# Attention weights split into f16 halves in SBUF and turned by DMA transposes, in place of f32 TensorE transposes evacuated from PSUM

## What was changed

VectorE copies the finished f32 tile p to one f16 buffer p_hi, and subtracts p_hi from p into p_lo, which lies over the first half of the same score buffer. SyncE then turns both with DMA transposes, SBUF to SBUF, into pT_hi and pT_lo. The TensorE transposes, ScalarE's hi_pT and VectorE's lo_pT are gone. There is one p_hi for all tiles, so the split of a tile waits until the high half of the tile before has landed; a score buffer is free for tile t + 4 when the low half of tile t has landed. The stores and loads share SyncE's queue with the 16 transposes of a batch. The scratch output of the dot products (dots_out) moves from SBUF into the half of the PSUM tensor that is no longer used.

```diff
-        dots_out = sb("dots_out", [P, 2, C], F32)
+        p_hi = sb("p_hi", [P, N], F16)
+        dots_out = tr_ps[:, 1, 0:2 * C].rearrange("p (i c) -> p i c", i=2)
+        def p_lo(t):
+            return score[:, t % RING, 0:N // 2].bitcast(F16)
 ...
 # SyncE
+            def transpose_p(b, s, t):
+                k = t // TK
+                cols = slice((t % TK) * P, (t % TK + 1) * P)
+                if t % TK == 0:
+                    wait_first(sp, v_done, GROUPS * (b - 1) + CT * (k + 1))
+                wait_first(sp, p_hi_made, NT * b + t + 1)
+                sp.dma_start_transpose(pT_hi[:, k, :, cols], p_hi[:]).then_inc(pT_hi_landed, 16)
+                wait_first(sp, p_split, NT * b + t + 1)
+                sp.dma_start_transpose(pT_lo[:, k, :, cols], p_lo(t)).then_inc(pT_lo_landed[t % RING], 16)
 # SyncE, iteration b: tile 0, store, tiles 1 to 5, store, tiles 6 and 7, load
 ...
 # ScalarE
-                wait(act, p_tr, NT * b + t + 1 - RING)
+                wait(act, pT_lo_landed[t % RING], 16 * (NT // RING * b + t // RING))
-            def hi_pT(b, s, t):
-                act.activation(pT_hi[:, k, :, (t % TK) * P:(t % TK + 1) * P],
-                               tr_ps[:, (s + t + 1) % 2].rearrange("p (j i) -> p j i", j=NT),
-                               ACT.Copy).then_inc(pT_hi_made, 1)
 ...
 # TensorE
 def mix_v:
-                pe.wait_ge(pT_split, NT * bb + TK * (k + 1))
+                pe.wait_ge(pT_hi_landed, 16 * (NT * bb + TK * (k + 1)))
+                for r in range(RING):
+                    pe.wait_ge(pT_lo_landed[r], 16 * (NT // RING * bb + k + 1))
-            def transpose_p(b, s, t):
-                for j in range(NT):
-                    mm = pe.transpose(tr_ps[:, (s + t + 1) % 2, j * P:(j + 1) * P],
-                                      score[:, t % RING, j * P:(j + 1) * P], ident[:])
-                mm.then_inc(p_tr, 1)
 ...
 # VectorE
-            def lo_pT(b, s, t):
-                dve.wait_ge(pT_hi_made, NT * b + t + 1)
-                dve.scalar_tensor_tensor(pT_lo[:, k, :, cols], tr_ps[:, (s + t + 1) % 2].rearrange("p (j i) -> p j i", j=NT),
-                                         1.0, pT_hi[:, k, :, cols], ALU.mult, ALU.subtract).then_inc(pT_split, 1)
+            def split_p(b, s, t):
+                r = t % RING
+                wait(dve, pT_hi_landed, 16 * (NT * b + t))
+                dve.wait_ge(p_made, NT * b + t + 1)
+                dve.tensor_copy(p_hi[:], score[:, r]).then_inc(p_hi_made, 1)
+                dve.wait_ge(p_hi_made, NT * b + t + 1)
+                dve.tensor_tensor(p_lo(t), score[:, r], p_hi[:], ALU.subtract).then_inc(p_split, 1)
 # VectorE, iteration b: split_p(t) stands right behind add_beta(t); every lo_pT is taken out
```

More of the change, by code:

```diff
@@ L153, in two_layers @@
             sem, ("relu_made", "leaky", "masked", "neg_max_made", "exp_made", "beta_ready", "p_made"))
-        p_tr, pT_hi_made, pT_split = map(sem, ("p_tr", "pT_hi_made", "pT_split"))
+        p_hi_made, p_split = map(sem, ("p_hi_made", "p_split"))
+        pT_hi_landed = sem("pT_hi_landed")
+        pT_lo_landed = [sem(f"pT_lo_landed_{r}") for r in range(RING)]
         v_done, v_hi_made, v_split, p1_done = map(sem, ("v_done", "v_hi_made", "v_split", "p1_done"))
@@ L224, in _ @@
             sp.dma_start(xin[:, 1], x_rows[1]).then_inc(x_loaded[1], 16)
[L226 to L248, removed]
+            def load(b, s, last):
+                wait_first(sp, x1_made, NT * (b - 1))
+                sp.dma_start(xin[:, s % 2], x_rows[B - 1] if last else of(x_rows, b)).then_inc(x_loaded[s % 2], 16)
@@ new lines, in store @@
+            def store(b, s, k):
+                wait_first(sp, out_made, ELU_RING + NT * b + TK * (k + 1))
+                sp.dma_start(of(out_rows, b)[:, k * TK:(k + 1) * TK],
+                             xmid[:, s % 2, k * TK:(k + 1) * TK]).then_inc(out_stored[s % 2][k], 16)
+            def transpose_p(b, s, t):
[7 more added lines that the diff above has]
+                sp.dma_start_transpose(pT_lo[:, k, :, cols], p_lo(t)).then_inc(pT_lo_landed[t % RING], 16)
@@ new lines, in run @@
+            def run(b, s, last):
+                attn, prev = has_attn(s), has_prev(s)
+                if attn:
+                    transpose_p(b, s, 0)
+                if prev:
+                    store(b - 1, s - 1, 0)
+                if attn:
+                    transpose_p(b, s, 1)
+                    transpose_p(b, s, 2)
+                    transpose_p(b, s, 3)
+                    transpose_p(b, s, 4)
+                    transpose_p(b, s, 5)
+                if prev:
+                    store(b - 1, s - 1, 1)
+                if attn:
+                    transpose_p(b, s, 6)
+                if attn:
+                    transpose_p(b, s, 7)
+                if last is not None:
+                    load(b + 3, s + 3, last)
@@ L249, in _ @@
+            load(2, 2, False)
+            run(0, 0, False)
+            with sp.Fori(0, PAIRS - 1) as q:
+                run(q * 2 + 1, 1, False)
+                run(q * 2 + 2, 2, False)
+            run(5, 5, True)
+            for b in range(6, B + 1):
+                run(b, b, None)
             for parity in range(2):
@@ L422, in keep_s2 @@
                 act.wait_ge(s2_done, b + 1)
-                act.activation(s2_rows[:], tr_ps[:, s % 2], ACT.Copy).then_inc(s2_made, 1)
+                act.activation(s2_rows[:], tr_ps[:, 0], ACT.Copy).then_inc(s2_made, 1)
             def relu(b, s, t):
@@ L471, in run @@
                     hi_v(b - 1, 1)
-                    hi_pT(b - 1, s - 1, 6)
                 if attn:
@@ L477, in run @@
                     hi_u(b + 1, 0)
-                if prev:
-                    hi_pT(b - 1, s - 1, 7)
                 if attn:
@@ L494, in run @@
                     exp(b, s, 1)
-                    hi_pT(b, s, 0)
                     relu(b, s, 3)
@@ L500, in run @@
                 if attn:
-                    hi_pT(b, s, 1)
                     relu(b, s, 4)
@@ L509, in run @@
                 if attn:
-                    hi_pT(b, s, 2)
                     exp(b, s, 4)
@@ L516, in run @@
                     relu(b, s, 6)
-                    hi_pT(b, s, 3)
                     exp(b, s, 5)
@@ L530, in run @@
                     exp(b, s, 6)
-                    hi_pT(b, s, 4)
                 if norm:
@@ L536, in run @@
                     exp(b, s, 7)
-                    hi_pT(b, s, 5)
                 if norm:
@@ L635, in spread_s2 @@
             def spread_s2(b, s):
-                wait(pe, pT_split, NT * b - 1)
+                wait(pe, s2_made, b)
                 pe.wait_ge(dots, 2 * NT * (b + 1))
                 for t in range(NT):
-                    mm = pe.transpose(tr_ps[:, s % 2, t * P:(t + 1) * P], s2_col[:, t:t + 1].broadcast_to([P, P]), ident[:])
+                    mm = pe.transpose(tr_ps[:, 0, t * P:(t + 1) * P], s2_col[:, t:t + 1].broadcast_to([P, P]), ident[:])
                 mm.then_inc(s2_done, 1)
-            def transpose_p(b, s, t):
[L644 to L648, removed]
-                for j in range(NT):
-                    mm = pe.transpose(tr_ps[:, (s + t + 1) % 2, j * P:(j + 1) * P],
-                                      score[:, t % RING, j * P:(j + 1) * P], ident[:])
-                mm.then_inc(p_tr, 1)
             def run(b, s, q):
@@ L662, in run @@
                     mix_u(b + 1, 0)
-                if prev:
-                    transpose_p(b - 1, s - 1, 7)
                 if attn and prev:
@@ L680, in run @@
                     spread_s2(b, s)
-                if attn and nxt:
-                    transpose_p(b, s, 0)
                 if prev:
@@ L688, in run @@
                     mix_v(b - 1, s - 1, 2)
[L689 to L692, removed]
                 if nxt:
@@ L700, in run @@
                     mix_v(b - 1, s - 1, 3)
-                if attn:
-                    transpose_p(b, s, 2)
                 if nxt:
@@ L708, in run @@
                     mix_u(b + 1, 2)
-                if attn:
-                    transpose_p(b, s, 3)
                 if prev:
@@ L719, in run @@
                 if attn:
-                    transpose_p(b, s, 4)
                     if nxt:
@@ L725, in run @@
                     mix_v(b, s, 0)
-                    transpose_p(b, s, 5)
                 if nxt:
@@ L734, in run @@
                     mix_v(b, s, 1)
-                    transpose_p(b, s, 6)
             pe.wait_ge(adjT_lo_made, TK)
@@ L844, in invert_sums @@
                 dve.reciprocal(inv_sum[:, s % 2, t], sum_scaled[:, t]).then_inc(inv_made, 1)
-            def lo_pT(b, s, t):
-                k = t // TK
-                cols = slice((t % TK) * P, (t % TK + 1) * P)
-                dve.wait_ge(pT_hi_made, NT * b + t + 1)
-                dve.scalar_tensor_tensor(pT_lo[:, k, :, cols], tr_ps[:, (s + t + 1) % 2].rearrange("p (j i) -> p j i", j=NT),
```

(22 more changed lines are left out.)

## The computation

```python
# layer 0: h = relu(layernorm(x))
norm_adj = adj * deg_inv_sqrt[:, None] * deg_inv_sqrt[None, :]
x = x + norm_adj @ (h @ weight) + bias
# layer 1: h = relu(layernorm(x)); hw = h @ W; s1 = hw @ a1; s2 = hw @ a2
e = leaky_relu(s1[:, :, None] + s2[:, None, :], 0.2) * adj[None]
att = softmax(e, axis=2)
x = x + elu(att @ hw + beta * hw)
```

## Where the time went without the edit

| what | value |
|---|---|
| median of 3 runs | 620.79 us (620.52 to 622.29) |
| span of the profiled execution | 620.5 us |
| TensorE (PE) busy | 522.2 us (84%) |
| VectorE (DVE) busy | 534.2 us (86%) |
| ScalarE (ACT) busy | 412.8 us (67%) |
| GpSimd (POOL) busy | 286.0 us (46%) |
| time of DMA packets, share of 16 engines | 10.5% and 0.4% on the two large queues |

### One profiled run, no edit

The page is one execution under the profiler, slowest core; times in us unless marked ns, Lnnn a source line. Parts: engine busy times, 40 slices in busy tenths (PEclk is TensorE's granted clock), DMA queues, the critical chain, the costliest instruction groups (busy, mean ns, idle before and its releaser), DMA issues.

```text
span 620.5 us, 9378 instructions
## 1 busy us (share of the span) xinstructions
PE 522.2 (84%) x2956; PEld 311.8 (50%) x2956; DVE 534.2 (86%) x1177; ACT 412.8 (67%) x645; POOL 286.0 (46%) x327
## 2 busy tenths in 40 slices
PE   2688839598989899959998899969998899858894
PEld 2544425255555455525555556535654555544552
DVE  3855797989999998979999998979999999979961
ACT  2654465767587686767497677747697668768752
POOL 0435172257535663565436653566345653533311
PEclk9999869799999899998999899989999999968999
DMA  9300200020102010020003000021003000000021
GB/s 317 131 1 1 69 0 2 0 69 2 34 1 72 31 36 2 34 69 1 34 0 102 0 34 1 34 69 34 0 0 102 0 34 1 34 2 34 2 68 34
DMA packets 20290, 23.06 MB, mean 37 GB/s; under 512 B 1184, under 2 KB 19232, under 8 KB 20256
## 3 DMA queue, kind: packets, MB, share of 16 engines
q1 hardware_dynamic: 18896, 22.02, 10.5%
q10 hardware_dynamic: 1360, 0.66, 0.4%
HBM read 14.29 MB, written 8.39 MB: 37 GB/s over the span
## 4 chain that ended last, share of the span: by engine, by line
DVE 56%; issue 16%; PE 11%; ACT 8%; POOL 6%; DMA 2%; DVEq 1%; POOLq 0%; ACTq 0%; SPq 0%
DVE score L829 12%; DVE score L823 10%; DVE dots_out L814 7%; DVE pT_lo L850 5%; DVE xmid L797 3%; ACT h_f L411 3%; DVE elu_neg L867 3%; DVE st L801 3%; DVE st L746 2%; POOL sc L291 2%; PE mix_ps L556 2%; PE mix_ps L558 2%; PE mix_ps L557 2%; DVE u_lo L855 2%; DMA adj_rows<-in_adj 2%
## 5 line engine op out<-in xcount | busy, mean ns | idle before, releaser
L317 POOL TENSOR_TENSOR xmid<-xmid,elu_neg 128x256 f32<-128x256 f32 x64 | 68.6, 1087 | 102.0 <-DVE elu_neg L867 102.0
L556 PE MATMUL mix_ps<-adjT_hi,h_hi 128*128 128x512 f16 x256 | 98.3, 384 | 13.9 <-POOL h_lo L301 12.6
L556 PE MATMUL mix_ps<-pT_hi,h_hi 128*128 128x512 f16 x256 | 98.8, 386 | 11.1 <-issue 7.4
L436 ACT ACTIVATE score<-score,neg_max 128x1024 f32<-128x1024 f32 x64 | 73.4, 1147 | 47.0 <-DVE neg_max L832 47.0
L557 PE MATMUL mix_ps<-pT_lo,h_hi 128*128 128x512 f16 x256 | 98.8, 386 | 0.0
L558 PE MATMUL mix_ps<-pT_hi,h_lo 128*128 128x512 f16 x256 | 98.5, 385 | 0.0
L557 PE MATMUL mix_ps<-adjT_lo,h_hi 128*128 128x512 f16 x256 | 98.5, 385 | 0.0
L558 PE MATMUL mix_ps<-adjT_hi,h_lo 128*128 128x512 f16 x256 | 98.3, 384 | 0.0
L823 DVE SCALAR_TENSOR_TENSOR score<-s_rows,s_col,score 128x1024 f32<-128x1024 f32 x64 | 89.6, 1400 | 5.3 <-ACT score L431 5.3
L829 DVE CUSTOM_DVE_ANT_0 score<-score,adj_rows 128x1024 f32<-128x1024 f32 x64 | 86.9, 1358 | 4.9 <-DVE score L823 4.6
L850 DVE SCALAR_TENSOR_TENSOR pT_lo<-tr_ps,pT_hi 128x1024 f16<-128x1024 f32 x64 | 77.6, 1213 | 11.8 <-ACT pT_hi L444 11.8
(11 more groups left out here) (87 smaller groups left out, 1015.5 us busy)
## 6 DMA issues: line engine op xcount, KB each, us to landing
xin<-in_x SPq DMA_DIRECT2D x9, 1024.0 KB, 5.5
out_x<-xmid SPq DMA_DIRECT2D x16, 512.0 KB, 2.9
adj_rows<-in_adj SPq DMA_DIRECT2D x4, 1024.0 KB, 12.7
score<-in_L_gnn_weight ACTq DMA_DIRECT2D x1, 256.0 KB, 5.1
score<-in_L_gnn_W ACTq DMA_DIRECT2D x1, 256.0 KB, 8.4
bias_rows<-in_L_gnn_bias ACTq DMA_DIRECT2D x1, 128.0 KB, 14.1
a_cols<-in_L_gnn_a ACTq DMA_DIRECT2D x1, 2.0 KB, 13.0
beta_col<-in_L_gnn_beta ACTq DMA_DIRECT2D x1, 0.5 KB, 14.5
```

The costliest lines, as they stand in the source:

```text
L317: pool.tensor_tensor(xmid[:, s % 2, t], xmid[:, s % 2, t], elu_neg[:, t % ELU_RING], ALU.add).then_inc(out_made, 1)
L436: act.activation(score[:, t % RING], score[:, t % RING], ACT.Exp, bias=neg_max[:, t:t + 1], scale=SLOPE, accum_out=row_sum[:, s % 2, t:t + ...
L556: pe.matmul(dst, left[0], right[0], start=first, stop=False)
```

## A guess before measuring

The prediction took VectorE to bound the kernel: 63 us more work less 15 us of regained idle time made about 669 us, and 16 us of waits for DMA transposes made 685 us, range 648 to 800.

## Measured

Slower: a run takes 14.5% more time than it did.

The kernel after takes 711.02 us (median of 3 runs, 710.69 to 712.65) against 620.79 us, a ratio of 1.145 with a 95% interval of 1.1421 to 1.1479: 90.2 us slower. Its profiled execution spans 708.9 us, 88.4 us more than the profiled execution of before.

The account below looks back on a forecast made before the run.

Parts of the forecast that it names:

- Its main step: VectorE, busy 92% of the window from 100 to 560 us, bounds the kernel and gets more work: 63 us.
- Two passes for one: On VectorE, a copy and a subtraction replace one 1213 ns pass: 0.98 us more a tile, 63 us for 64 tiles.
- The copy: VectorE's copy of a tile to f16, put between half a subtraction and a whole one, about 0.75 us.
- The gaps that the dependence adds: On VectorE, 0.15 us a tile between the copy and the subtraction, which depend on each other.
- The subtraction: VectorE's subtraction for the low half of each tile, put at 1.29 us from the 1293 ns of its SBUF form.
- Idle time regained: VectorE wins back 15 us: 11.8 us idled for the evacuated half and a few more where TensorE was late.
- The 11.8 us of waits for the evacuated half: VectorE's idle time waiting for ScalarE's evacuation, expected to come back as part of the 15 us gain.
- DMA transposes: On SyncE's queue, landings delay VectorE's splits through the single p_hi: 16 us added, a third of a microsecond for most tiles.
- the 4 us that the forecast left for each: A batch of about 64 us holds 16 transposes, so each may take 4 us before the queue bounds the kernel.
- The concern that widened the range upwards: DMA transposes of over 4 us each would bound the kernel through their queue, taking it to 750 us and beyond.

## Looking back

### Why the prediction was right in its direction and short in its size

The prediction said slower, 685 us, in a range of 648 to 800; 711.02 us lies inside, 26 us above the middle forecast. Its main step was that VectorE bounds the kernel and is given more work. That held, and it is the main cause. VectorE splits each attention tile with two passes from SBUF (copy to f16, then subtraction) in place of one subtraction from PSUM, 139.2 us in place of 77.6. Put into the kernel before by themselves, with TensorE's transposes kept and no DMA transpose, the two passes made it 688.81 us against 623.21: 65.6 of the 90.2 us. The kernel after without the subtraction took 628.22 us, with all 128 DMA transposes in it.

- **Two passes for one: forecast 63 us, measured 70.5 us on VectorE (61.6 busy, 8.9 of gaps).** The copy was put at 0.75 us and took 0.737. The gaps that the dependence adds, put at 0.15 us a tile, were about 0.14 (6.7 us before the copy without its DMA wait and 2.2 us before the subtraction, over 64 tiles). The subtraction is the term that was put too low, at 1.29 us against a mean of 1.439: its median is 1.226, but 13 of the 64 took over 1.6 us, and each of these began while a GpSimd pass was running. By the Trainium skill (VectorE: DVE Perf Modes, the perf-mode tier table) an f32 copy within SBUF runs at twice the rate of a two-input operation; the medians here agree in kind, 0.694 against 1.226 us for the same 1024 columns.
- **Idle time regained: forecast 15 us, measured next to none.** VectorE's idle time rose from 620.5 - 534.2 = 86.3 us to 708.9 - 613.0 = 95.9, by 9.6 us. The new gaps make 8.9 of that and a wait for a landing 1.2, so all other waits together fell by 0.5 us. The 11.8 us of waits for the evacuated half did go. But VectorE waited 5.4 us more for ScalarE's relu, 2.9 more for the output exponentials, and smaller amounts elsewhere. This is the step that failed: a wait taken out was counted as time won, where the work behind it went on to the next wait. It is 14.5 us of the shortfall.
- **DMA transposes: forecast 16 us of waits for p_hi, measured 1.2 us.** A transpose landed 3.1 to 3.3 us after its issue (medians) and kept SyncE's queue 1.2 us, under the 4 us that the forecast left for each. With DMA transposes for batch 0 alone the kernel took 710.16 us and VectorE was busy the same 613.0 us. The concern that widened the range upwards had next to no part in the time. The Trainium skill (SBUF — State Buffer, Who interferes with whom) has DMA on access ports apart from those of the engines; that unchanged 613.0 us, at a DMA share of 0.12 in place of 0.36, agrees.
- **The dot products' scratch in PSUM: not priced, 6 to 9 us.** The prediction passed over this line of the diff. With the scratch back in SBUF the kernel took 704.34 us and VectorE's busy time fell by 6.4 us.
- **The longer addition of beta: not foreseen, 9.8 us.** Its median is 343 ns before and after; its mean went from 455 to 607. Six of the 64, one in each of six batches, take 2.02 to 2.03 us, 1.69 over the median, which makes 10.1 us and so accounts for all of it. The one followed in the trace ran beside a subtraction of GpSimd and ended 0.15 us behind it. Why these meet GpSimd and did not before was not tried.
- **TensorE's lower clock: without effect that shows.** The granted clock fell from 0.96 to 0.87 in the middle of the run once TensorE had no transposes between its products. With 512 filler transposes put there it was 0.92, and the kernel took 710.37 us.

The sum between the two spans: 70.5 (two passes for one, with their gaps) + 6.4 (scratch) + 9.8 (beta) + 1.2 (landing) - 0.5 (idle time regained) = 87.4 of the 88.4 us. The forecast's 63 - 15 + 16 = 64 us is 24 us short of that. That two of its errors cancel is luck: 15 us of idle time were not regained, and 16 us of waits for landings hardly came.

### What to carry to other kernels

Ask first which engine ends last, and add up a change on that engine alone: 133 us taken off TensorE and ScalarE returned nothing here, while 62 us more on VectorE, put into the kernel before by themselves, cost 65.6. The DMA transposes needed their operand split in SBUF ahead of them; before, the evacuation from PSUM did half of the split on ScalarE, and that half came to VectorE, which had no room. Price each line of the diff, also the one that only finds a place for a scratch buffer, and don't book a removed wait as time won until you see what would be waited for next.

### What the runs showed of the hardware

The VectorE pass that read PSUM kept its length beside GpSimd, and the passes that took its place, with their operands in SBUF, didn't. Durations (min, median, max in ns) of the pass that went, from the kernel before:

```profile
L850 DVE SCALAR_TENSOR_TENSOR pT_lo<-tr_ps,pT_hi x64: 1191/1215/1225, 93.5 to 596.8; 128x1024 f16<-128x1024 f32 x64
```

of the addition of beta, from the same kernel:

```profile
L838 DVE SCALAR_TENSOR_TENSOR score<-beta_ident,row_sum,score x64: 337/343/823, 86.0 to 594.2; 128x128 f32<-128x128 f32 x64
```

and of the two passes that came and of the addition of beta, from the kernel after:

```profile
L840 DVE CAST p_hi<-score x64: 693/694/1100, 85.5 to 678.1; 128x1024 f16<-128x1024 f32 x64
...
L842 DVE TENSOR_TENSOR score<-score,p_hi x64: 1224/1226/3031, 86.6 to 678.8; 128x1024 f16<-128x1024 f32 x64
...
L828 DVE SCALAR_TENSOR_TENSOR score<-beta_ident,row_sum,score x64: 320/343/2030, 84.8 to 676.5; 128x128 f32<-128x128 f32 x64
```

The longest of the removed pass is 10 ns over its median, though 12 of the 64 began while a full-width GpSimd pass (128x256 or more) was running; the longest subtraction is 1.8 us over. In the kernel after, each of the 13 subtractions, 8 copies and 21 additions of beta that took over a tenth more than the median began while such a GpSimd pass was running, and the 7 copies and subtractions during which one began kept their length. What the means of copy and subtraction lie above their medians makes 64 x (0.043 + 0.213) = 16 us of the 61.6 for the two new passes. The Trainium skill (SBUF — State Buffer, Who interferes with whom) says that a VectorE instruction with two SBUF inputs, or a copy in a two-port mode, contends with GpSimd's reads for a shared pair of ports, and that whichever started first keeps it. Two collisions in the traces agree: an addition of beta (0.34 us as a rule) took 2.03 us when a GpSimd pass of 2.60 us had begun 0.72 us ahead of it, and ended 0.15 us behind that; a copy (0.69 us as a rule), in the kernel before with the two new passes, took 2.58 us when a GpSimd pass of 2.13 us had begun 0.10 us ahead, and ended 0.55 us behind it.

A scratch output in PSUM made the accumulator read behind each dot product longer, 138 ns against 77 to 79 with the scratch in SBUF, and a dot product followed the last by 0.38 us in place of 0.34.
